# Score products from stacked split parts: two heads in 96 rows, filled by 36 copies a batch

## The chip, the cores and the metric

One core of a Trainium2 chip runs the whole kernel. The metric is the device time of an execution in microseconds, as the median of the runs. Engines by their names in the profile: PE is TensorE (PEld its weight loads), DVE VectorE, ACT ScalarE, POOL GpSimd, SP SyncE, which here only issues transfers (SPq in the trace).

## The reference, cut to what matters

A decoder layer over 64 sequences (batches) of 128 tokens with 256 features, all float32: causal self-attention, a gated cross-attention, and a mixture of 16 experts, each followed by a layer norm. The part concerned is the self-attention with 16 heads of 16 features:

```
q = rope(heads(x @ W_q.T + b_q))
k = rope(heads(x @ W_k.T + b_k))
scores = einsum('bhtd,bhsd->bhts', q, k)
probs = softmax((scores + mask) / sqrt(16), axis=-1)
```

## The kernel before, in words

The program has four parts, one after the other: decoder_attention (self-attention, cross-attention, norms and router for all batches), choose_tokens, run_experts, finish. The change lies in the first.

decoder_attention works through 32 pairs of batches (g, with j = 0 or 1 inside the pair) in a software pipeline written out by hand. Every engine has a body(i), a pass, called for i from -1 to 34, the middle ones in a hardware loop. A pass has eight steps s, one for each unit of four heads of the pair i (unit t = s % 4 of batch j = s // 4). In each step TensorE transposes the probabilities of the unit s (transpose_probs), makes the scores of the unit two steps on (scores), and weighs the values of the unit one step back (weigh_values); between these, the lists under `if s == ...` place the other work: projections of the pair i + 1, output projection of i and i - 1, cross-attention of i - 1 and i - 2, router of i - 3. Engines work in the order in which the lists stand and meet through semaphores (need waits for a count). Bank 5 of PSUM is shared by the projections of q, k and v, their transposes, x1, the normed rows and the router.

Products are made in split form: a float32 operand is kept as a high part rounded to float32r and a low part, the rest, and PASSES = ((0, 0), (0, 1), (1, 0)) names the three products that are summed.

The way of q and k of one batch n = 2g + j: project_qk (PE, line 559) into bank 5; qk_out (DVE, 1086) adds the bias; rope_products_of and rope_sums (POOL, 439 and 450); transpose_qk (PE, 575) back to bank 5; qkT_out (ACT, 903) writes the high part and qkT_low (DVE, 1103) the low part of qkT, which has a buffer for each j (line 116). Then kblocks (SP, 349 to 360) copies the k rows of each head from qkT to kblock, a tile that holds every head's 16 rows in a column block of its own and zeros elsewhere. That takes 16 transfers a batch, SBUF to SBUF, each of 16 rows with two pieces of 512 bytes (16 KB). scores (PE, 591 to 607) multiplies, after a bf16 matmul that writes the causal mask:

```
pe.matmul(bank[t % 2][:], ident_bf[:], mask[:]..., start=True, stop=False)
for k, (a, b) in enumerate(PASSES):
    last = pe.matmul(bank[t % 2][:], qkT[:, j, a, c, :], kblock[:, b, c, h0:h0 + HU, :]..., ...)
```

so the 128 rows of eight heads meet the blocks of four heads, 512 columns, three times a unit. maxima (DVE, 1110), exponentials (ACT, 883) and probs_out (DVE 1119, ACT 895) follow.

SyncE's queue in a pass (body, line 362), in this order: kblocks of (i, 1); the stores of x2 of i - 3; the loads of x for i + 2 (load_x, 326); the load of cT of i - 1; kblocks of (i + 1, 0); the load of xb of i; the stores of logits and normed rows of i - 3. In TensorE's order, the scores of (i + 1, 0) begin in step 6 of pass i, those of (i, 1) in step 2.

Of the kernel before, what the change touches and what calls it, by code (L numbers as in the profile page):

```python
# [50 lines left out]
PASSES = ((0, 0), (0, 1), (1, 0))  # L51

# [11 lines left out]
def decoder_attention(nc, d, x2_dram, rows_dram, logits_dram, probs):  # L64


    with ExitStack() as ctx:
# [48 lines left out]
        qkT = sb("qkT", [P, 2, 2, 2 * DC, T], F32R)  # L116
        kblock = sb("kblock", [P, 2, DC, H // DC, T], F32R)
# [70 lines left out]
        kblock_ready = [sem(f"kblock_ready{c}") for c in range(DC)]  # L188
# [88 lines left out]
        N_FIXED = 9  # L277
# [28 lines left out]
        LAST_PASS = NG + 2  # L306
# [4 lines left out]
        def passes(engine, body):  # L311
            for i in range(-1, FIRST_FULL):
# [12 lines left out]
        def _(sp):  # L325
# [23 lines left out]
            def kblocks(g, j):  # L349
# [12 lines left out]
            def body(i):  # L362
                back = i - 1 if isinstance(i, int) else sp.snap(i - 1)
                kblocks(i, 1)
# [5 lines left out]
                load_x(sp, i + 2, 0)  # L370
                if exists(i - 1):
                    need(sp, xscores_done, G * (i - 1))
                    sp.dma_start(cT_raw[:], d["cT"][:, :, bass.ts(back, GT)]).then_inc(cT_loaded, 16)
                load_x(sp, i + 2, 1)
                kblocks(i + 1, 0)
                if exists(i):

                    need(sp, pre1_ready, G * i)
                    sp.dma_start(xb[:], d["x"][:, bass.ts(i, G), :]).then_inc(x_loaded, 16)
                if exists(i - 3):  # L380
                    need(sp, lgT_ready, i - 2)
                    sp.dma_start(logits_dram[:, bass.ts(i - 3, GT)], lgT[:]).then_inc(lgT_stored, 16)
                    for j in range(G):
                        n = G * (i - 3) + j
                        need(sp, row_ready, n + 1)
                        sp.dma_start(rows_dram[:, bass.ts(n, 1), :], row[:, j:j + 1, :]).then_inc(row_stored[j], 16)
            passes(sp, body)
# [6 lines left out]
        def _(pool):  # L394
# [15 lines left out]
            pool.memset(kblock[:].bitcast(F32), 0.0).then_inc(consts, 1)  # L410
# [111 lines left out]
            def body(i):  # L522
# [3 lines left out]
                split_x(i + 1, 1)  # L526
                rope_products_of(i + 1, 0)
                rope_sums(i + 1, 0)
                split_context(i - 1)
                norm1_root(i - 1, 1)  # L530
                for j in range(G):
                    gate_ends(i - 2, j)
                split_x(i + 2, 0)
                rope_products_of(i + 1, 1)
                rope_sums(i + 1, 1)
                keep_x1(i - 1)
                norm2_roots(i - 2)
                add_bias(i)
            split_x(0, 0)
# [3 lines left out]
        def _(pe):  # L543
# [15 lines left out]
            def project_qk(g, j):  # L559
# [5 lines left out]
                need(pe, v_ready, G * g + j)  # L565
                split_product(bank[5][:], lambda a, c: xT[:, a, c, tok], lambda b, c: wqk[:, b, c, :], DC).then_inc(qk_done, 1)

            def project_v(g, j):
# [3 lines left out]
                need(pe, qkT_ready, G * g + j + 1)  # L572
                split_product(bank[5][:, 0:D], lambda a, c: xT[:, a, c, tok], lambda b, c: wv[:, b, c, :], DC).then_inc(v_done, 1)

            def transpose_qk(g, j):
# [3 lines left out]
                if j == 0:  # L579

                    need(pe, xnT_ready, G * (g - 3))
                else:
                    need(pe, x1T_copied, g - 1)
                    need(pe, lgT_ready, g - 3)
# [6 lines left out]
            def scores(g, j, t):  # L591
# [4 lines left out]
                c = t // (UNITS // DC)  # L596
                h0 = HU * (t % (UNITS // DC))

                need(pe, probs_ready, u - 1)
                if t % (UNITS // DC) == 0:  # L600
                    need(pe, kblock_ready[c], 16 * (H // DC) * (n + 1))
# [60 lines left out]
            def transpose_x1(g):  # L662
# [4 lines left out]
                if exists(g + 2):  # L667
                    need(pe, qkb_ready, G * (g + 3))
                else:
                    need(pe, v_ready, min(N // T, G * (g + 2)))  # L670
                    need(pe, xnT_ready, G * (g - 1))
# [114 lines left out]
            def transpose_xn(g, j):  # L786
# [3 lines left out]
                if exists(g + 4):  # L790
                    need(pe, qkb_ready, G * (g + 4) + 1)
                else:
                    need(pe, v_ready, min(N // T, G * (g + 4)))
# [8 lines left out]
            def router(g, j):  # L802
# [4 lines left out]
                need(pe, x1T_copied, g + 3 if exists(g + 2) else NG)  # L807
# [15 lines left out]
            def body(i):  # L823
# [3 lines left out]
                for s in range(G * UNITS):  # L827
# [3 lines left out]
                    if s == 0:  # L831
                        cross_scores(i - 2, 0)
                        cross_values(i - 2, 1, 0)
                        project_v(i, 1)
                    if s == 1:
                        project_qk(i + 1, 0)
                        transpose_out(i - 1, 1)
                        cross_scores(i - 2, 1)
                        transpose_cross(i - 2, 0)
                    if s == 2:  # L840
                        transpose_heads(i - 1, 1)
                        for j in range(G):
                            transpose_xn(i - 3, j)
                        cross_weigh(i - 2, 0)
                        transpose_cross(i - 2, 1)
                    if s == 3:
                        project_out(i - 1, 1)
                        transpose_qk(i + 1, 0)
                        cross_weigh(i - 2, 1)
                        transpose_mixed(i - 2, 0)  # L850
                    if s == 4:
                        project_v(i + 1, 0)
                        transpose_mixed(i - 2, 1)
                        gate(i - 2, 0)
                        project_qk(i + 1, 1)
                    if s == 5:
                        transpose_out(i, 0)
                        gate(i - 2, 1)
                        transpose_x1(i - 1)
                        features(i - 1, 1)  # L860
                    if s == 6:
                        transpose_heads(i, 0)
                        for j in range(G):
                            router(i - 3, j)
                        cross_values(i - 1, 0, 1)
                        features(i - 1, 0)
                        router_T(i - 3)
                    if s == 7:
                        cross_values(i - 1, 1, 1)
                        cross_values(i - 1, 0, 0)  # L870
                        project_out(i, 0)
                        transpose_qk(i + 1, 1)
# [3 lines left out]
        def _(act):  # L876
# [26 lines left out]
            def qkT_out(g, j):  # L903
# [126 lines left out]
            def body(i):  # L1030
                for s in range(G * UNITS):
# [3 lines left out]
                    if isinstance(i, int) and i == 0 and s == 0:  # L1035
                        fold_out()
                    if s == 2:
                        cross_probs_out(i - 2, 0)
                    if s == 3:
                        cross_probs_out(i - 2, 1)  # L1040
                    if s == 4:
                        mixed_out(i - 2, 1)
                        mixedT_out(i - 2, 0)
                    exponentials(*unit(i, s + 1))
# [6 lines left out]
                    if s == 2:  # L1051
                        cross_exponentials(i - 2, 1)
                        heads_out(i - 1, 1)
                        for j in range(G):
                            xnT_out(i - 3, j)
                    if s == 3:
                        mixed_out(i - 2, 0)
                        qkT_out(i + 1, 0)
                    if s == 4:
                        out_evacuate(i, 0)  # L1060
                        mixedT_out(i - 2, 1)
                    if s == 5:
                        gate_tanh(i - 2, 0)
                        x1T_out(i - 1)
                        features_out(i - 1, 1)
                    if s == 6:
                        heads_out(i, 0)
                        gate_tanh(i - 2, 1)
                        features_out(i - 1, 0)
                        logitsT_out(i - 3)  # L1070
                    if s == 7:
                        for j in range(G):
                            router_exponentials(i - 3, j)
                        qkT_out(i + 1, 1)
# [4 lines left out]
        def _(dve):  # L1079
# [23 lines left out]
            def qkT_low(g, j):  # L1103
                if not exists(g):
                    return
                need(dve, qkT_high, G * g + j + 1)
                dve.tensor_tensor(qkT[:, j, 1].rearrange("p c t -> p (c t)"), bank[5][:],
                                  qkT[:, j, 0].rearrange("p c t -> p (c t)").bitcast(F32), ALU.subtract).then_inc(qkT_ready, 1)
# [182 lines left out]
            def body(i):  # L1291
                for s in range(G * UNITS):
# [5 lines left out]
                    if s == 0:  # L1298
                        qkT_low(i, 1)
                        values_out(i - 2, 0, 0)  # L1300
                    if s == 4:
                        mixedT_low(i - 2, 0)
                    if s % 2 == 0:
                        probs_out(*unit(i, s))
                    maxima(*unit(i, s + 2))
                    if s == 0:
                        cross_maxima(i - 2, 0)
                        norm1_stats(i - 1, 0)
                        values_out(i - 2, 1, 0)
                        v_out(i, 1)  # L1310
                    if s == 1:
                        qk_out(i + 1, 0)
                        normalise_heads(i - 1, 1)
                        cross_maxima(i - 2, 1)
                        for j in range(G):
                            rms_norm(i - 3, j)
                        norm1(i - 1, 0)
                    if s == 2:
                        heads_low(i - 1, 1)
                        cross_reciprocal(i - 2, 0)  # L1320
                    if s == 3:
                        norm1_stats(i - 1, 1)
                        cross_reciprocal(i - 2, 1)
                        qkT_low(i + 1, 0)
                    if s == 4:
                        v_out(i + 1, 0)
                        norm1(i - 1, 1)
                        mixedT_low(i - 2, 1)
                        gate_out(i - 2, 0)
                    if s == 5:  # L1330
                        qk_out(i + 1, 1)
                        normalise_heads(i, 0)
                        gate_out(i - 2, 1)
                        x1T_low(i - 1)
                        gate_and_stats(i - 2, 0)
                    if s == 6:
                        heads_low(i, 0)
                        for j in range(G):
                            router_maximum(i - 3, j)
                        values_out(i - 1, 0, 1)  # L1340
                        gate_and_stats(i - 2, 1)
                    if s == 7:
# [3 lines left out]
                        for j in range(G):  # L1346
                            router_probs(i - 3, j)
# [809 lines left out]
```

## Time and profile before

| | us |
|---|---|
| median of 3 runs (2018.15 to 2027.05) | 2021.79 |
| the profiled execution | 2026.59 |
| its span, first to last instruction | 2024.8 |
| TensorE busy | 1705.5 (84%) |
| VectorE busy | 1472.0 (73%) |
| ScalarE busy | 968.6 (48%) |
| GpSimd busy | 1077.9 (53%) |

The profile is of one execution. Attention takes the first two thirds of the span, the choice of tokens a short stretch of about 150 us, and the experts the rest. Shares over the whole span mix these stages. Busy times are of overlapping instructions taken together; a matmul's own duration is longer than the distance from it to the next, because they are pipelined.

### The profile page before, as it was taken

To read this page: it belongs to the slowest core of one execution; us is meant where nothing else is said; L and a number is where in the kernel's file an instruction comes from. 1 tells how busy PE (TensorE), PEld (TensorE's weight loads), DVE (VectorE), ACT (ScalarE), POOL (GpSimd) and SP (SyncE) were. 2 spreads that over 40 slices of the span, in tenths; PEclk is the share of its full clock that TensorE was granted. 3 is DMA by queue.
4 is the path that set the end of the run, shared out by engine and by line. 5 is a ranking of instruction groups with operands and counts; after the bars stand their busy time and mean duration, and the time that the engine had idled before them with its cause. 6 is when DMAs were issued, how large, how long until landed. Compare 5 with 4: busy or idle time off the path is not lost. (4 is left out here: it accounts for less than half of the span.)

```text
span 2024.8 us, 42549 instructions
## 1 busy us (share of the span) xinstructions
PE 1705.5 (84%) x12597; PEld 1421.9 (70%) x12722; DVE 1472.0 (73%) x3489; ACT 968.6 (48%) x2607; POOL 1077.9 (53%) x1468
## 2 busy tenths in 40 slices
PE   5899999999999999999999999961145989999960
PEld 4687877787778777877787777851144878888850
DVE  2567777777777777777777777757894777777745
ACT  1555555555555555555555555530023434433316
POOL 3545555555555555555555555320007888888833
PEclk8999999999999999999999999985577999999985
DMA  3112111111111111111111111100004544444418
GB/s 105 45 32 57 41 44 45 55 41 44 45 55 41 44 45 55 41 44 45 55 41 44 45 55 36 46 28 28 0 3 145 132 122 123 122 128 128 130 23 332
DMA packets 134563, 136.14 MB, mean 67 GB/s; under 512 B 34081, under 2 KB 119969, under 8 KB 128753
## 3 DMA queue, kind: packets, MB, share of 16 engines
q1 hardware_dynamic: 118448, 109.80, 17.8%
q0 software_dynamic: 14336, 17.35, 5.0%
q10 hardware_dynamic: 1728, 8.39, 1.0%
q8 instruction: 24, 0.39, 0.1%
q14 instruction: 27, 0.21, 0.0%
HBM read 83.95 MB, written 34.70 MB: 59 GB/s over the span
## 5 line engine op out<-in xcount | busy, mean ns | idle before, releaser
L891 ACT ACTIVATE probs_a<-bank,nmax 128x128 f32<-128x128 f32 x1024 | 290.3, 371 | 45.7 <-DVE nmax L1116 45.6
L605 PE MATMUL bank<-kblock,qkT 128*128 128x512 f32 x768 | 269.1, 459 | 0.8 <-DMA kblock<-qkT 0.8
L1116 DVE TENSOR_REDUCE nmax<-bank 128x4 f32<-128x512 f32 x256 | 175.3, 685 | 98.7 <-PE bank L605 96.5
L1861 PE MATMUL cbank<-xeT,w 128*128 128x512 f32 x768 | 196.8, 415 | 29.8 <-ACT h_full L1915 24.3
L1915 ACT ACTIVATE h_full<-cbank,b 128x512 f32<-128x512 f32 x128 | 88.1, 688 | 235.9 <-PE cbank L1861 180.4
L1861 PEld LDWEIGHTS cbank<-xeT,w 128*128 128x128 f32 x768 | 150.6, 199 | 71.1 <-ACT h_full L1915 30.5
L1878 PE MATMUL cbank<-w,h 128*128 128x256 f32 x1536 | 184.3, 280 | 0.6 <-DVE h L1959 0.6
L1878 PEld LDWEIGHTS cbank<-w,h 128*128 128x128 f32 x1536 | 181.1, 188 | 1.9 <-DVE h L1959 1.0
L605 PEld LDWEIGHTS bank<-kblock,qkT 128*128 128x128 f32 x768 | 146.4, 191 | 20.6
L620 PE MATMUL bank<-ident,probs_a 128*128 128x128 f32 x1024 | 156.6, 276 | 0.7 <-DVE wxv L1188 0.6
L447 POOL TENSOR_TENSOR by_cos<-qkb,rope_cos 128x512 f32<-128x512 f32 x64 | 81.7, 1276 | 108.3 <-DVE qkb L1092 108.3
L269 POOL TENSOR_TENSOR pool_pad<-eps_col 1x1 f32<-1x1 f32 x128 | 29.1, 227 | 195.9 <-DMA cT_raw<-in_cT 168.2
L620 PEld LDWEIGHTS bank<-ident,probs_a 128*128 128x128 f32 x1024 | 118.1, 141 | 11.3 <-DVE wxv L1188 0.7
L1813 POOL DMA_INDIRECT x_rows<-y,scatter_rows x64 | 107.5, 1680 | 18.1 <-issue 18.1
L552 PE MATMUL bank<-wqk,xT 128*128 128x512 f32 x384 | 105.9, 412 | 12.3 <-DVE wv L1084 10.4
L1957 DVE CAST h<-h_full 128x512 fp32r<-128x512 f32 x128 | 87.9, 687 | 38.4 <-ACT h_full L1915 38.0
L901 ACT ACTIVATE probs_T<-bank 128x512 f32<-128x512 f32 x128 | 76.4, 597 | 76.2 <-PE bank L620 76.2
L552 PE MATMUL bank<-wg,mixedT 128*128 128x256 f32 x768 | 109.0, 292 | 1.2 <-DVE mixedT L1225 1.1
L634 PE MATMUL bank<-probs_T,v_aug 128*32 128x128 f32 x2048 | 109.0, 285 | 0.0
L634 PEld LDWEIGHTS bank<-probs_T,v_aug 128*32 128x32 f32 x2048 | 40.4, 108 | 92.8 <-issue 92.3
L552 PEld LDWEIGHTS bank<-wg,mixedT 128*128 128x128 f32 x768 | 97.4, 192 | 1.9 <-DVE mixedT L1225 1.9
L502 POOL TENSOR_TENSOR rrms<-mv,eps_col 128x2 f32<-128x2 f32 x32 | 6.2, 194 | 171.7 <-DVE mv L1251 171.7
(266 smaller groups left out, 4453.6 us busy)
## 6 DMA issues: line engine op xcount, KB each, us to landing
w_raw<-in_w SPq DMA_DIRECT2D x32, 1024.0 KB
kblock<-qkT SPq DMA_DIRECT2D x1024, 16.0 KB, 1.8
normed_rows<-row SPq DMA_DIRECT2D x64, 136.0 KB, 1.7
xT_raw<-in_xT SPq DMA_DIRECT2D x64, 128.0 KB, 2.7
xb<-in_x SPq DMA_DIRECT2D x32, 256.0 KB, 2.8
cT_raw<-in_cT SPq DMA_DIRECT2D x32, 256.0 KB, 3.2
x_rows<-x SPq DMA_DIRECT2D x64, 128.0 KB, 1.7
total_d<-x_rows SPq DMA_DIRECT2D x6, 1024.0 KB, 15.6
```

What stands on the lines that cost most here:

```text
L447: pool.tensor_tensor(by_cos[:], v, rope_cos[:].unsqueeze(2).to_broadcast(both), ALU.mult).then_inc(rope_products, 1)
L552: last = pe.matmul(out, stationary(a, c), moving(b, c), start=(k == 0 and c == 0), stop=(k == len(PASSES) - 1 and c == chunks - 1))
L605: last = pe.matmul(bank[t % 2][:], qkT[:, j, a, c, :], kblock[:, b, c, h0:h0 + HU, :].rearrange("p h k -> p (h k)"), start=False, stop=(k ...
L620: last = pe.transpose(bank[2][:, h * T:(h + 1) * T], probs_a[:, t, h], ident[:])
L634: last = pe.matmul(bank[3 + j][2 * HD * h:2 * HD * (h + 1), t * T:(t + 1) * T], v_aug[:, j, HU * t + h, :], probs_T[:, t % 2, h], start=Tr ...
L891: last = act.activation(probs_a[:, t, h], bank[t % 2][:, h * T:(h + 1) * T], ACT.Exp, bias=nmax[:, UNITS * j + t, h:h + 1])
L1116: dve.tensor_reduce(out=nmax[:, UNITS * j + t], in_=bank[t % 2][:].rearrange("p (h k) -> p h k", h=HU), axis=AX_X, op=ALU.max, negate=True ...
L1813: pool.indirect_dma_start(sum_all, bass.IndirectOffsetOnAxis(ap=scatter_rows[:, k, q:q + 1], axis=0), y[:, k, q], None, compute_op=ALU.add ...
L1861: last = pe.matmul(bank[m % 2][:], w1[:, k, a, c, m * P:(m + 1) * P], xeT[:, b, c, :], start=(s == 0 and c == 0), stop=(s == 2 and c == DC ...
L1878: last = pe.matmul(bank[5 + q % 2][:, 0:D], h[:, k, a, m, q * P:(q + 1) * P], w2[:, k, b, m, :], start=(s == 0 and m == 0), stop=(s == 2 a ...
L1915: act.activation(h_full[:, m % 2], bank[m % 2][:], ACT.Gelu, bias=b1[:, k, m:m + 1]).then_inc(gelu_ready, 1)
L1957: dve.tensor_copy(h[:, k, 0, m], h_full[:, m % 2]).then_inc(h_high, 1)
```

## The change

The scores of two heads are made by one matmul with a contraction of 96 rows: the three products of PASSES lie under each other, 32 rows (two heads of 16) for each. A tile qstack holds q (for each of 8 tiles of two heads: the high, high and low parts), a tile kstack k (high, low, high), where each of the two heads has its own column block and zeros in the other's rows. Both have a buffer for each j; rows 96 to 127 stay zero. spread takes the place of kblocks: for each of the three parts, 4 transfers of 32 rows for q and 8 of 16 rows for k, each with two pieces of 512 bytes a row, 36 a batch. qkT loses its buffer for each j, so qkT_out now waits until all transfers of the batch before have landed. scores waits, at the first unit of a batch, for all 36 transfers of it. The two spreads of a pair stand in SyncE's order where kblocks of (i + 1, 0) stood and at the end. project_qk and the x loads start a pass earlier (FIRST_PASS is -2), and steps are moved in the lists of all engines: the router's transposes and products from steps 2 and 6 to 0 to 2, transpose_qk of (i + 1, 0) from step 3 to 2 and of (i + 1, 1) from 7 to 5, project_qk of (i + 1, 0) from step 1 to step 7 of the pass before, rms_norm from step 1 to step 7 of the pass before, and waits on bank 5 that go with that.

```diff
-        qkT = sb("qkT", [P, 2, 2, 2 * DC, T], F32R)
-        kblock = sb("kblock", [P, 2, DC, H // DC, T], F32R)
+        qkT = sb("qkT", [P, 2, 2 * DC, T], F32R)
+        qstack = sb("qstack", [P, 2, TILES, T], F32R)
+        kstack = sb("kstack", [P, 2, 2, TILES, T], F32R)
...
+            def spread(g, j):
...
                 need(sp, qkT_ready, n + 1)
-                for c in range(DC):
-
-                    need(sp, scores_ready, UNITS * (n - 1) + UNITS // DC * (c + 1))
-                    for h in range(H // DC):
-                        rows = slice(HD * h, HD * (h + 1))
-                        sp.dma_start(kblock[rows, :, c, h, :].bitcast(F32), qkT[rows, j, :, DC + c, :].bitcast(F32)).then_inc(kblock_ready[c], 16)
+                for part, (a, b) in enumerate(PASSES):
+                    at = part * PAIR
+                    for h in range(ROWSETS):
+                        rows = slice(h * PAIR, (h + 1) * PAIR)
+                        tiles = qstack[at:at + PAIR, j].rearrange("r (c h) t -> r h c t", h=ROWSETS)
+                        sp.dma_start(tiles[:, h].bitcast(F32), qkT[rows, a, 0:DC, :].bitcast(F32)).then_inc(stacked[j][part], 16)
+                    for h in range(ROWSETS):
+                        for x in range(2):
+                            rows = slice(h * PAIR + x * HD, h * PAIR + (x + 1) * HD)
+                            tiles = kstack[at + x * HD:at + (x + 1) * HD, j, x].rearrange("r (c h) t -> r h c t", h=ROWSETS)
+                            sp.dma_start(tiles[:, h].bitcast(F32), qkT[rows, b, DC:2 * DC, :].bitcast(F32)).then_inc(stacked[j][part], 16)
...
+                if t == 0:
+                    for part in range(len(PASSES)):
+                        need(pe, stacked[j][part], 16 * STACK_COPIES * (g + 1))
...
-                for k, (a, b) in enumerate(PASSES):
-                    last = pe.matmul(bank[t % 2][:], qkT[:, j, a, c, :], kblock[:, b, c, h0:h0 + HU, :].rearrange("p h k -> p (h k)"),
-                                     start=False, stop=(k == len(PASSES) - 1))
+                for k in range(2):
+                    tile = 2 * t + k
+                    last = pe.matmul(bank[t % 2][:, k * 2 * T:(k + 1) * 2 * T], qstack[:, j, tile, :],
+                                     kstack[:, j, :, tile, :], start=False, stop=(k == 1))
...
-                need(act, scores_ready, UNITS * (n - 1))
+                for part in range(len(PASSES)):
+                    need(act, stacked[1 - j][part], 16 * STACK_COPIES * (g + j))
                 need(act, qkT_done, n + 1)
-                act.activation(qkT[:, j, 0].rearrange("p c t -> p (c t)"), bank[5][:], ACT.Copy).then_inc(qkT_high, 1)
+                act.activation(qkT[:, 0].rearrange("p c t -> p (c t)"), bank[5][:], ACT.Copy).then_inc(qkT_high, 1)
```

The lists of ScalarE after the change, around the two qkT_out: step 2 has cross_probs_out, the exponentials, logitsT_out, heads_out, the cross exponentials and the router exponentials; step 3 begins with qkT_out of (i + 1, 0); step 6 has features_out and then qkT_out of (i + 1, 1) ahead of its exponentials. TensorE's step 2 has, behind its three unit steps, transpose_cross, router_T, transpose_heads, cross_weigh and transpose_qk of (i + 1, 0), which waits for lgT_ready of logitsT_out. VectorE's qkT_low stands at the head of steps 3 and 6.

## Rows read from the trace of the kernel before

**Rows 1.** The page: busy tenths of TensorE in 40 slices of the span.

```profile
PE   5899999999999999999999999961145989999960
```

**Rows 2.** Windows, the middle of the attention stage; after the times: clock, DMA share, GB/s.

```profile
300.00:1150.00 850.00, 821.54 (x6425) 673.65 (x6508) 660.77 (x1575) 490.85 (x1533) 456.88 (x735) 1.00 0.17 46
```

**Rows 3.** SyncE's instructions by tile, 300 to 1200 us: ns min/median/max, first and last start.

```profile
L360 SPq DMA_DIRECT2D kblock<-qkT x707: 585/593/679, 307.8 to 1199.9; - x177
...
DMA to landing us min/median/max: 1.8/1.8/1.9
...
L369 SPq DMA_DIRECT2D x_rows<-x x44: 337/345/353, 318.4 to 1169.3; - x44
...
L373 SPq DMA_DIRECT2D cT_raw<-in_cT x22: 598/599/600, 320.6 to 1170.9; - x22
...
L379 SPq DMA_DIRECT2D xb<-in_x x22: 432/433/434, 336.6 to 1186.9; - x22
```

**Rows 4.** Timeline of SyncE's queue in one pass: start, length, what.

```profile
712.70 10.30 SPq L360 DMA_DIRECT2D kblock<-qkT  x16
...
725.45 0.60 SPq L373 DMA_DIRECT2D cT_raw<-in_cT  x1
...
729.37 11.90 SPq L360 DMA_DIRECT2D kblock<-qkT  x16
```

**Rows 5.** Timeline of TensorE, from step 6 of one pass to step 2 of the next.

```profile
740.76 1.05 PE L605 MATMUL bank<-kblock,qkT 128*128 128x512 f32 x3
...
749.55 0.87 PE L552 MATMUL bank<-wo,headsT 128*128 128x256 f32 x6
750.26 0.60 PE L588 MATMUL bank<-ident,roped 128*128 128x128 f32 x4
...
757.31 1.68 PE L552 MATMUL bank<-wqk,xT 128*128 128x512 f32 x6
758.82 0.60 PE L644 MATMUL bank<-ident,outT 128*128 128x128 f32 x4
...
760.15 0.38 PE L756 MATMUL bank<-ident,xprobs 128*128 128x128 f32 x2
...
760.84 1.05 PE L605 MATMUL bank<-kblock,qkT 128*128 128x512 f32 x3
761.82 0.43 PE L634 MATMUL bank<-probs_T,v_aug 128*32 128x128 f32 x8
```

**Rows 6.** Timeline of ScalarE, the steps that lie around qkT_out.

```profile
721.41 0.39 ACT L966 ACTIVATE xprobs<-bank,xbias 128x128 f32<-128x128 f32 x1
...
722.21 0.38 ACT L926 ACTIVATE headsT<-bank 128x256 fp32r<-128x256 f32 x1
...
724.62 0.38 ACT L976 ACTIVATE xprobs_T<-bank 128x256 f32<-128x256 f32 x1 [0.42 <-PE bank L756]
724.91 1.14 ACT L891 ACTIVATE probs_a<-bank,nmax 128x128 f32<-128x128 f32 x4
...
727.72 0.60 ACT L910 ACTIVATE qkT<-bank 128x512 fp32r<-128x512 f32 x1 [0.44 <-PE bank L588]
...
746.44 0.37 ACT L1028 ACTIVATE lgT<-bank 16x256 f32<-16x256 f32 x1
...
748.20 0.29 ACT L1021 ACTIVATE lexp<-lg,lmax 128x16 f32<-128x16 f32 x1
```

**Rows 7.** The opening: a window with its granted clock, and TensorE's timeline in it.

```profile
46.00:52.00 6.00, 5.40 (x21) 4.87 (x22) 2.70 (x7) 2.30 (x9) 0.41 (x2) 0.50 0.06 14
...
48.30 1.84 PE L605 MATMUL bank<-kblock,qkT 128*128 128x512 f32 x3
```

**Rows 8.** Timelines of GpSimd and of SyncE's queue at the start.

```profile
3.91 3.50 POOL L410 MEMSET kblock<- 128x4096 f32 x1
...
20.70 38.24 SPq L360 DMA_DIRECT2D kblock<-qkT  x32
```

**Rows 9.** Timeline of TensorE, step 2 of pass 31, the last pair's second batch.

```profile
1285.97 1.04 PE L605 MATMUL bank<-kblock,qkT 128*128 128x512 f32 x3
```

More of the change, by code:

```diff
@@ L51 @@
 PASSES = ((0, 0), (0, 1), (1, 0))
+TILES = H // 2
+PAIR = 2 * HD
+ROWSETS = P // PAIR
 VW = D + 2
@@ L311, in passes @@
         def passes(engine, body):
-            for i in range(-1, FIRST_FULL):
+            for i in range(FIRST_PASS, FIRST_FULL):
                 body(i)
@@ L409, in _ @@
             pool.memset(v_aug[:, :, :, HD:HD + 1], 1.0).then_inc(consts, 1)
-            pool.memset(kblock[:].bitcast(F32), 0.0).then_inc(consts, 1)
+            pool.memset(kstack[:].bitcast(F32), 0.0).then_inc(consts, 1)
+            pool.memset(qstack[:].bitcast(F32), 0.0).then_inc(consts, 1)
             pool.memset(wxv[:, :, :, :, D:VW].bitcast(F32), 0.0).then_inc(consts, 1)
@@ L571, in project_v @@
                 tok = slice(j * T, (j + 1) * T)
-                need(pe, qkT_ready, G * g + j + 1)
+                if j == 0:
+                    need(pe, qkb_ready, G * (g + 1))
+                elif exists(g + 1):
+                    need(pe, qkb_ready, G * (g + 1) + 1)
+                else:
+                    need(pe, qkT_ready, G * (g + 1))
                 split_product(bank[5][:, 0:D], lambda a, c: xT[:, a, c, tok], lambda b, c: wv[:, b, c, :], DC).then_inc(v_done, 1)
@@ L831, in body @@
                     if s == 0:
+                        project_v(i, 1)
                         cross_scores(i - 2, 0)
                         cross_values(i - 2, 1, 0)
-                        project_v(i, 1)
+                        for j in range(G):
+                            transpose_xn(i - 3, j)
                     if s == 1:
-                        project_qk(i + 1, 0)
                         transpose_out(i - 1, 1)
                         cross_scores(i - 2, 1)
+                        for j in range(G):
+                            router(i - 3, j)
@@ L1036, in body @@
                         fold_out()
+                    if s == 1:
+                        for j in range(G):
+                            xnT_out(i - 3, j)
                     if s == 2:
@@ L1039, in body @@
                     if s == 3:
-                        cross_probs_out(i - 2, 1)
+                        qkT_out(i + 1, 0)
+                        mixed_out(i - 2, 0)
                     if s == 4:
-                        mixed_out(i - 2, 1)
                         mixedT_out(i - 2, 0)
+                    if s == 5:
+                        mixedT_out(i - 2, 1)
+                    if s == 6:
+                        features_out(i - 1, 1)
+                        qkT_out(i + 1, 1)
+                    if s == 7:
+                        features_out(i - 1, 0)
                     exponentials(*unit(i, s + 1))
@@ L1051, in body @@
                     if s == 2:
+                        logitsT_out(i - 3)
+                        heads_out(i - 1, 1)
                         cross_exponentials(i - 2, 1)
-                        heads_out(i - 1, 1)
                         for j in range(G):
-                            xnT_out(i - 3, j)
+                            router_exponentials(i - 3, j)
                     if s == 3:
-                        mixed_out(i - 2, 0)
-                        qkT_out(i + 1, 0)
+                        cross_probs_out(i - 2, 1)
                     if s == 4:
                         out_evacuate(i, 0)
-                        mixedT_out(i - 2, 1)
+                        mixed_out(i - 2, 1)
                     if s == 5:
@@ L1298, in body @@
                     if s == 0:
-                        qkT_low(i, 1)
+                        qk_out(i + 1, 0)
                         values_out(i - 2, 0, 0)
+                    if s == 3:
+                        qkT_low(i + 1, 0)
                     if s == 4:
+                        qk_out(i + 1, 1)
                         mixedT_low(i - 2, 0)
+                    if s == 6:
+                        qkT_low(i + 1, 1)
                     if s % 2 == 0:
@@ L1323, in body @@
                         cross_reciprocal(i - 2, 1)
-                        qkT_low(i + 1, 0)
+                        for j in range(G):
+                            router_probs(i - 3, j)
                     if s == 4:
```

106 lines of the change are left out of this document (44 added, 62 removed).

## The prediction

> **What bounds the kernel now.** I read the page first for the shares by slice, then one window of the attention stage, then the durations and the timeline of SyncE's queue, and last the timelines of TensorE and ScalarE in the steps that the change touches. The page shows TensorE at nine tenths in nearly every slice of the first two thirds of the span [rows 1]. In the middle of that stage TensorE is busy 821.5 of 850 us, VectorE 660.8 (78%), ScalarE 58%, the transfer engines 17%, with the clock granted in full, that is at 2.4 GHz [rows 2]. So TensorE sets the pace there, and the pace is regular: the load of xb returns 22 times from 336.6 to 1186.9 us, so a pass (two batches, eight steps) takes 850.3 / 21 = 40.5 us [rows 3].
>
> What is easily overlooked is the queue of SyncE. One kblock copy keeps it for 593 ns (585 to 679 over 707 copies) [rows 3], and the next starts some 50 ns later: 16 copies take 10.30 us from the first start to the last end, so one starts every (10.30 - 0.593) / 15 = 0.647 us [rows 4]. The price is not one of bytes: the load of cT, 16 times as large and with one side contiguous, also takes 599 ns, a load contiguous on both sides 433, a store of plain 128 rows 345 [rows 3]. Two batches now take about 22 us of a 40.5 us pass; the queue has room, and the copies of one batch hide beside other work because qkT has a buffer for each of the two batches.
>
> **What the change takes away.** Three matmuls of 512 columns for a unit of four heads become two of 256. Six of 512 columns take 758.82 - 757.31 = 1.51 us, 0.25 each, six of 256 columns 750.26 - 749.55 = 0.71 us, 0.12 each; a unit's 761.82 - 760.84 = 0.98 us is three of 0.25 and 0.22 for the mask [rows 5]. A unit saves 0.755 - 0.24 = 0.515 us, a pass of eight units 4.1, the 32 pairs 132 us, all of it on the engine that sets the pace. If nothing else came in, the pass would be 36.4 us; VectorE's 78% of 40.5 is 31.5, so TensorE would still be the bound and the kernel would take 2021.8 - 132 = 1890 us.
>
> **What it adds.** A batch now needs 36 copies instead of 16. Each has 16 or 32 rows with a contiguous source and a destination in two pieces per row, the form of the cT load (599 ns) seen from the other side; between 345 and 679 ns I take 593, that of the same queue's SBUF to SBUF copies. From the first start to the last landing a batch then takes 35 x 0.647 + 1.8 (start to landing [rows 3]) = 24.45 us. The bytes are not the trouble: 0.75 MB a batch instead of 0.25 adds 1 MB to a pass, on engines that are busy 17%.
>
> Second, qkT is single now. qkT_out of a batch waits for all 36 copies of the batch before, and scores waits for all 36 of its own. This makes a ring: copies of batch 0, qkT_out, qkT_low, copies of batch 1, qkT_out, qkT_low, copies of batch 0 of the next pair. No two of its links overlap, and the time of a pass can't be less than the ring's.
>
> The link from batch 0 to batch 1: TensorE's transposes are done before it waits in step 6, ScalarE and VectorE have qkT_out and qkT_low near the head of step 6, so it costs what it costs now: from the start of qkT_out at 727.72 to SyncE's first copy at 729.37, 1.65 us, and 0.1 for the wait itself [rows 4, 6], 1.75.
>
> The link from batch 1 to the next pair is longer, because engines issue in order. TensorE waits in step 2 ahead of transpose_cross, and ScalarE waits for that transpose ahead of everything it has in steps 2 and 3. When the copies land, TensorE does the scores (0.22 for the mask, 0.24), weigh_values (0.43) and transpose_cross (0.38) [rows 5], 1.27 us, or about 2.1 after a pause: between 46 and 52 us the granted clock is 0.50, that is 1.2 GHz, after TensorE had waited in the kernel's opening, and three score matmuls take 1.84 us instead of 1.04 to 1.05 [rows 5, 7]. Then ScalarE: cross_probs_out 0.38, the four exponentials 1.14, logitsT_out 0.37, heads_out 0.38, the cross exponentials 0.80, two router exponentials 0.3 each, in all 3.7, less some 0.3 where they overlap, 3.4 [rows 6]. Transpose_qk needs lgT_ready and falls inside that. With 0.1 for the wake-up and 1.65 for the handover to SyncE the link is 2.1 + 0.1 + 3.4 + 1.65 = 7.2 us; the bounds are 5 (clock in full, queues nearly empty) and 9.
>
> The ring is 2 x 24.45 + 1.75 + 7.2 = 57.85 us a pass, against 40.5. TensorE's work between the two waits doesn't reach it: from the scores of step 6 to those of step 2 it takes 760.84 - 740.76 = 20.1 us now [rows 5], 18 with the savings of four steps, and the ring leaves 26.2. So the 132 us turn into idle time of TensorE and bring nothing.
>
> **What costs nothing.** All moved steps (transposes and router ahead, rope and x split reordered on GpSimd, the new bank-5 waits) stand under the roughly 20 us a pass in which TensorE now waits; should the ring be shorter than I think, they count again, by some tenths. On SyncE, the x2 stores, the two x loads and the cT load are queued behind the copies of batch 1, and logits, rows and xb behind those of batch 0: about 2.5 us (two at 345 ns, three at 0.6) [rows 3, 4] and 1.5 us, which fit beside the 7.2 link and nearly beside the 1.75 one; cT lands some 5 us after the copies, while its features come in step 5. The memset of qstack, half of kblock's 3.50 us [rows 8], delays the first projection by 0.7, as TensorE waits there for weights as well.
>
> **The sum.** The first copies start at 20.7 now [rows 8], 21.4 then. Batch 0 of pair 0 has landed at 45.9, batch 1 at 72.1, batch 1 of pair 31 after 31 more rings, 31 x 57.85 = 1793.4, less 6.6 for the first three passes, where the cross attention and router work in the long link is missing: 1858.9. The same point of before is the scores at 1285.97 [rows 9], with 2024.8 - 1286.0 = 738.8 us behind it; I take off 2 for the shorter scores. Span 1858.9 + 736.8 = 2595.7; outside the span lie 2026.59 - 2024.8 = 1.8, together 2597.5. The profiled execution is 4.8 us above the median of the runs, so the forecast against that median is **2593 us**, 28% slower.
>
> A rule of the Trainium skill speaks the other way here ("DMA: Bandwidth & Descriptors", section "Issuing engines are not separate DMA queues"): the time on the sequencer to initiate a transfer "is usually small relative to the DMA itself". By it the copies would hide and the sum would be the 1890 us above; the rows, with 0.6 us of issue for 1.8 us to landing, do not bear it out for copies this small. It is the first rival below, taken to its end.
>
> **Rivals.** *Cheap issue* (not slower): the form of the new copies costs the queue far less than 593 ns. The ring equals today's pass when 70 x + 3.6 + 8.95 = 40.5, at x = 0.40 us from start to start. The cheapest transfer on the queue, 345 ns and a gap of 50 [rows 3], lies just there and would give 40.2 a pass, 2028 us in all; below it the time falls towards 1890. Against it: every transfer with a strided side is near 600. I give it 1 in 100 for no change and 2 for faster.
>
> *The queue alone*: the handovers hide, and only SyncE's occupation counts, 72 x 0.647 + some 4.7 for the rest = 51.3 a pass, 2593 - 31 x 6.55 = 2390 us. The single qkT speaks against it: 5 in 100.
>
> *Cold TensorE*: the pauses hold the clock at 1.2 GHz throughout. With the factor 1.84 / 1.05 = 1.75 the 18 us between step 6 and step 2 become 31.5 and pass the ring's 26.2: 5.3 us more a pass, 2593 + 31 x 5.3 = 2757 us. For it: the low level in the opening [rows 7]. Against it: where the work is dense the stage runs at the upper level throughout [rows 2], and dense work remains between the pauses. 8 in 100.
>
> **How the numbers follow.** The forecast has the other 84 in 100. Its own bounds: 31 x (5 - 7.2) = -68 and +56 from the long link; from the spacing, which a stretch with one wait in it puts at (11.90 - 0.593) / 15 = 0.754 [rows 4] and which may be 0.635 at best (the shortest copy of 585 and the gap): 31 x 70 x 0.012 = -26, and at 0.69, between the two, +93. I take 2470 to 2720, which leaves out the three rivals, 16 in 100 together. Half a percent, 10 us, is what a measurement of this kernel can tell from no change: slower 0.97, same 0.01, faster 0.02.
>
> **What would show it.** SyncE nearly always issuing, each copy about 0.6 us; a pass of 58 us; TensorE with two pauses a pass ending on the copies, in steps 6 and 2, about 8 and 11 us; its busy time down by some 130 us, its share near 60%; qkT_out the head of ScalarE's waits. The forecast falls if a copy holds the queue for less than 0.4 us, if copies of both batches are under way at once, or if TensorE stays without pauses.

## The result and the profile after

The changed kernel takes 2579.28 us (2575.81 to 2582.44) against 2021.37 us of the kernel before beside it: a ratio of 1.2756, interval 1.2722 to 1.2789. The forecast was 2593 us in 2470 to 2720. The profiled execution has a span of 2576.3 us.

First the page of the changed kernel: TensorE's tenths by slice, and two of the costliest groups; behind the second bar stand the idle time before them and what ended it.

```profile
PE   4457667766776677667766766776651359999980
...
L619 PE MATMUL bank<-mask,ident_bf 128*128 128x512 bf16 x256 | 111.4, 435 | 530.3 <-DMA kstack<-qkT 530.3
...
L927 ACT ACTIVATE qkT<-bank 128x512 fp32r<-128x512 f32 x64 | 37.8, 590 | 438.5 <-DMA kstack<-qkT 422.9
```

The nines of [rows 1] are sixes and sevens, over a stage that is some 550 us longer. TensorE stands 530 us ahead of the mask matmul that opens the scores of a batch (L619), until the copies have landed; ScalarE stands 423 us for the same copies ahead of qkT_out. The same window as in [rows 2] shows every engine with less to do in a given time, and the transfer engines at 20%:

```profile
300.00:1150.00 850.00, 592.13 (x4520) 506.86 (x4519) 424.13 (x1125) 340.38 (x1095) 312.97 (x525) 0.84 0.20 51
```

SyncE's instructions by tile, 300 to 1200 us, which answer to [rows 3]:

```profile
L370 SPq DMA_DIRECT2D kstack<-qkT x758: 585/593/1617, 307.8 to 1200.0; - x190
L365 SPq DMA_DIRECT2D qstack<-qkT x380: 585/597/1323, 305.1 to 1196.2; - x190
...
DMA to landing us min/median/max: 1.8/1.8/3.1
...
L397 SPq DMA_DIRECT2D xb<-in_x x16: 363/363/372, 331.5 to 1185.9; - x16
```

A copy costs the queue 593 or 597 ns, as the kblock copies did. The load of xb returns every (1185.9 - 331.5) / 15 = 56.96 us, where it was 40.5. The queue's timeline over one pass shows where these go:

```profile
705.31 2.65 SPq L365 DMA_DIRECT2D qstack<-qkT  x4
...
723.29 5.05 SPq L370 DMA_DIRECT2D kstack<-qkT  x8
728.72 0.37 SPq L389 DMA_DIRECT2D logits<-lgT  x1
...
731.08 2.55 SPq L365 DMA_DIRECT2D qstack<-qkT  x4
...
748.95 5.05 SPq L370 DMA_DIRECT2D kstack<-qkT  x8
...
762.11 2.66 SPq L365 DMA_DIRECT2D qstack<-qkT  x4
```

36 copies run from 705.31 to 728.34, one every (23.03 - 0.593) / 35 = 0.641 us. The last one started at 727.75 and landed by 1.8 later, at 729.55; the next batch starts at 731.08. So the short link, from batch 0 to batch 1, is 1.53 us. In the same way the second batch has landed at 755.2 and the next pair starts at 762.11: the long link is 6.9 us. With 24.24 us from the first start to the last landing of a batch, 2 x 24.24 + 1.53 + 6.9 = 56.9 us, the pass. TensorE and ScalarE in the same pass:

```profile
729.69 0.58 PE L619 MATMUL bank<-mask,ident_bf 128*128 128x512 bf16 x1 [11.32 <-DMA kstack<-qkT]
729.72 0.99 PE L623 MATMUL bank<-kstack,qstack 128*128 128x256 f32 x2
...
734.80 0.58 PE L623 MATMUL bank<-kstack,qstack 128*128 128x256 f32 x2
735.31 0.43 PE L652 MATMUL bank<-probs_T,v_aug 128*32 128x128 f32 x8
...
745.30 0.65 PE L816 MATMUL bank<-ident,row 128*128 128x128 f32 x4 [1.92 <-DVE v_aug L1120]
...
755.39 0.59 PE L619 MATMUL bank<-mask,ident_bf 128*128 128x512 bf16 x1 [3.91 <-DMA kstack<-qkT]
```

```profile
757.71 0.38 ACT L993 ACTIVATE xprobs_T<-bank 128x256 f32<-128x256 f32 x1 [8.84 <-PE bank L774]
...
760.78 0.57 ACT L927 ACTIVATE qkT<-bank 128x512 fp32r<-128x512 f32 x1
```

Two pauses a pass end on the copies, 11.3 us in step 6 and 3.9 us in step 2. Behind the second, ScalarE goes from cross_probs_out at 757.71 without a gap through everything it has ahead of qkT_out at 760.78: that is the long link. The two score matmuls take 0.99 us right behind a pause and 0.58 five us later. Four windows show the clock (behind the five busy times): the end of a pause, the work behind it, later work, and a stretch with the next pause in it.

```profile
327.50:330.00 2.50, 0.00 (x0) 0.00 (x0) 0.00 (x0) 0.00 (x0) 0.00 (x0) 0.50 0.11 25
330.00:340.00 10.00, 9.44 (x63) 8.39 (x64) 5.11 (x12) 5.59 (x18) 3.45 (x8) 0.66 0.30 83
340.00:352.00 12.00, 10.08 (x88) 8.69 (x86) 8.66 (x26) 3.61 (x13) 4.94 (x9) 1.00 0.16 36
352.00:357.00 5.00, 0.11 (x2) 0.00 (x0) 1.80 (x5) 0.00 (x0) 1.01 (x2) 0.69 0.11 25
```

At the end of the pause the clock is granted at half (0.50), 1.2 GHz; of the 10 us of work that follow part runs at the low level (0.66 in the mean), before the clock is at 2.4 GHz (1.00).

### The profile page after: what moved, and what is told of

Its sections match the earlier page's. It is cut to its first block and busy times, and to the rows that moved or that the text cites. A ratio compares the mean times of both kernels' runs of the same rounds, so it can differ in the third digit from the quotient of the medians.

```text
span 2576.3 us, 43455 instructions
## 1 busy us (share of the span) xinstructions
PE 1714.2 (67%) x12466; PEld 1471.4 (57%) x12466; DVE 1385.8 (54%) x3489; ACT 947.8 (37%) x2607; POOL 1052.5 (41%) x1469
## 5 line engine op out<-in xcount | busy, mean ns | idle before, releaser
L619 PE MATMUL bank<-mask,ident_bf 128*128 128x512 bf16 x256 | 111.4, 435 | 530.3 <-DMA kstack<-qkT 530.3
L619 PEld LDWEIGHTS bank<-mask,ident_bf 128*128 128x128 bf16 x256 | 25.6, 100 | 544.0 <-issue 542.3
L1127 DVE TENSOR_TENSOR qkT<-bank,qkT 128x512 fp32r<-128x512 f32 x64 | 44.3, 692 | 436.7 <-ACT qkT L927 436.7
L927 ACT ACTIVATE qkT<-bank 128x512 fp32r<-128x512 f32 x64 | 37.8, 590 | 438.5 <-DMA kstack<-qkT 422.9
L623 PE MATMUL bank<-kstack,qstack 128*128 128x256 f32 x512 | 177.8, 434 | 0.0
L273 POOL TENSOR_TENSOR pool_pad<-eps_col 1x1 f32<-1x1 f32 x128 | 23.9, 187 | 297.4 <-DMA cT_raw<-in_cT 297.2
L638 PEld LDWEIGHTS bank<-ident,probs_a 128*128 128x128 f32 x1024 | 126.4, 146 | 10.5 <-ACT probs_T L917 0.7
L652 PE MATMUL bank<-probs_T,v_aug 128*32 128x128 f32 x2048 | 124.9, 322 | 0.0
L623 PEld LDWEIGHTS bank<-kstack,qstack 128*128 128x128 f32 x512 | 114.5, 224 | 13.4
L993 ACT ACTIVATE xprobs_T<-bank 128x256 f32<-128x256 f32 x64 | 24.6, 385 | 260.4 <-PE bank L774 260.4
```

The source lines that it names most:

```text
L623: last = pe.matmul(bank[t % 2][:, k * 2 * T:(k + 1) * 2 * T], qstack[:, j, tile, :], kstack[:, j, :, tile, :], start=False, stop=(k == 1))
L638: last = pe.transpose(bank[2][:, h * T:(h + 1) * T], probs_a[:, t, h], ident[:])
L652: last = pe.matmul(bank[3 + j][2 * HD * h:2 * HD * (h + 1), t * T:(t + 1) * T], v_aug[:, j, HU * t + h, :], probs_T[:, t % 2, h], start=Tr ...
```

## The experiments

My theory was that the count of copies on one queue sets the pass, through the ring of two spreads and two links. Rivals: bytes or transfer engines; the form of the copy; the single qkT; the moved steps or the 96-row matmuls themselves.

**Fewer bytes, same count.**

```diff
-sp.dma_start(tiles[:, h]..., qkT[rows, a, 0:DC, :]...)
+sp.dma_start(tiles[:, h, :, 0:T // 4]..., qkT[rows, a, 0:DC, 0:T // 4]...)
```

(and k likewise)

> The changed kernel with its 36 two-piece copies, but each piece only 32 of the 128 columns (it leaves out the copying of three quarters of q and k, so the scores are of incomplete data). If the count of copies on the queue sets the time, nothing changes: 2579 us within 0.5%, 0.64 us from copy to copy. If bytes or the transfer engines had a part, the time falls: with a quarter of the bytes by up to a few hundred us.

One run: 2574.69 us, 0.2% below the change, with 593 and 596 ns a copy. The window of the stage shows what a quarter of the copies' bytes did:

```profile
300.00:1150.00 850.00, 590.24 (x4469) 505.63 (x4527) 425.71 (x1125) 339.72 (x1095) 312.80 (x525) 0.84 0.13 31
```

The transfer engines fall from 20% to 13%, the rate from 51 to 31 GB/s, and the time stays. So bytes have no part in it that this run can show.

**Another form of copy.** The tiles lie in the order (h c) instead of (c h), so that a copy is one run of 1 KB a row on both sides.

```diff
-tiles = qstack[at:at + PAIR, j].rearrange("r (c h) t -> r h c t", h=ROWSETS)
+tiles = qstack[at:at + PAIR, j, DC * h:DC * (h + 1), :].rearrange("r c t -> r (c t)")
...
-tile = 2 * t + k
+c, h = divmod(2 * t + k, ROWSETS)
+tile = DC * h + c
```

> The changed kernel with the eight tiles of qstack and kstack in another order, so that each of the 36 copies is one run of 1 KB a row on both sides; same bytes, same count, same waits. If the queue's price hangs on the form of the copy (345 ns and a gap of 50, as the plain store), the ring is 2 x (35 x 0.39 + 1.8) + 8.4 = 39.3 us and the kernel comes to about 2030 us. If every copy costs the queue 0.64 us whatever its form, it stays at 2579.

2560.58 us, ratio to before 1.2643 (1.262 to 1.2667). The queue's rows by tile:

```profile
L370 SPq DMA_DIRECT2D kstack<-qkT x768: 576/589/1303, 307.1 to 1198.4; - x192
L365 SPq DMA_DIRECT2D qstack<-qkT x384: 537/590/1708, 304.5 to 1193.3; - x192
```

589 instead of 593: my idea that the price hangs on the number of pieces was wrong. A copy from SBUF to SBUF costs 0.59 us with one piece a row, with two, and with pieces of 128 bytes. The spacing falls from 0.641 to 0.633 us, and 72 x 0.008 us over 32 pairs is about the 19 us by which the time fell.

**Two buffers of qkT.** qkT gets its buffer for each j again, and lgT moves into the free end of the staging tile to make room.

```diff
-need(act, stacked[1 - j][part], 16 * STACK_COPIES * (g + j))
+need(act, stacked[j][part], 16 * STACK_COPIES * g)
```

> The changed kernel with a qkT buffer for each batch of the pair again, so that qkT_out no longer waits for the copies of the batch before; everything else as changed. If the queue alone were the bound (rival), a pass would take 72 x 0.641 + 4.5 = 50.7 us instead of 57.0: about 2385 us. The theory of the ring says that only the short link opens (copies of batch 1 right behind those of batch 0, some 1 us a pass), since the long link is made by the order of work on ScalarE and TensorE, which still wait in step 2 for the copies: about 2545 us, 30 to 60 below the change.

2561.95 us, ratio 1.2659 (1.2636 to 1.2681): 17 us below the change, less than I expected. The queue:

```profile
712.91 5.05 SPq L370 DMA_DIRECT2D kstack<-qkT  x8
718.34 0.37 SPq L389 DMA_DIRECT2D logits<-shared  x1
...
720.50 2.55 SPq L365 DMA_DIRECT2D qstack<-qkT  x4
...
738.38 5.04 SPq L370 DMA_DIRECT2D kstack<-qkT  x8
...
751.52 2.65 SPq L365 DMA_DIRECT2D qstack<-qkT  x4
```

From the last end of batch 0 to the first copy of batch 1 it is 720.50 - 717.96 = 2.54 us instead of 731.08 - 728.34 = 2.74: the logits, row and xb transfers stand there anyway. These 0.2 us a pass make only some 6 of the 17 us. Most of the rest comes from the first passes, where SyncE has no logits and rows to send between the two batches and the short link does open: the load of xb of pass 4 starts at 322.3 instead of 331.5 us. The long link stays, 8.1 us from end to start as before. So the single qkT is not what makes the ring; the order of work behind TensorE's wait in step 2 is.

**Both edits together.**

> Both edits together: a qkT buffer for each batch and copies that are one run a row. A spread takes 35 x 0.39 + 1.8 = 15.5 us. From qkT_out in step 3 to the scores of step 6 TensorE has about 13.5 us of work at full clock, so a stall of 2 to 4 us stays there, and none in step 2: a pass of 39 to 40 us, 1990 to 2030 us, little better than the contiguous copies alone. If the two edits simply removed the bound, it would be the 36.4 us of TensorE's own work and about 1890 us.

2543.15 us, ratio 1.2563 (1.2542 to 1.2584), 36 below the change, the sum of the two; the expectation fell with the form's price.

**Copies by halves**, on top of both edits: 18 copies for units 0 and 2 first, then 18 for units 1 and 3.

```diff
-if t == 0:
-    for part in range(len(PASSES)):
-        need(pe, stacked[j][part], 16 * STACK_COPIES * (g + 1))
+if t < 2:
+    need(pe, stacked[j][t], 16 * STACK_COPIES * (g + 1))
```

> The kernel of the run with both edits, with the copies of a batch ordered by halves: first the 18 that hold the heads of units 0 and 2, then the 18 of units 1 and 3, a semaphore for each half, and the scores of unit 0 wait for the first half alone. The long link then runs beside the second half of the copies, and nothing is left of the ring but the queue: 72 x 0.633 + 4.7 = 50.3 us a pass, about 2370 to 2390 us, SyncE issuing nearly without a pause. The rival, that the engines' order and not the queue holds the pass, gives no change against 2543.

2417.36 us, ratio 1.1955 (1.1936 to 1.1973). Now the queue alone is left:

```profile
714.56 1.22 SPq L370 DMA_DIRECT2D kstack<-qkT  x2
716.16 0.35 SPq L389 DMA_DIRECT2D logits<-shared  x1
716.70 0.86 SPq L393 DMA_DIRECT2D normed_rows<-row  x2
717.82 0.36 SPq L397 DMA_DIRECT2D xb<-in_x  x1
718.28 0.54 SPq L366 DMA_DIRECT2D qstack<-qkT  x1
```

```profile
L397 SPq DMA_DIRECT2D xb<-in_x x18: 354/356/368, 300.2 to 1187.5; - x18
```

Between 300 and 1150 us SyncE waits for nothing that the profile shows; the longest gap of the pass is 0.65 us, ahead of the x2 stores at 741.60, and xb returns every (1187.5 - 300.2) / 17 = 52.2 us. I had 50.3: the other transfers with their address instructions take 52.2 - 72 x 0.633 = 6.6 us a pass, not 4.7.

**A second queue.** ScalarE issues the 12 copies of the third part.

```diff
+act.dma_start(tiles[:, h].bitcast(F32), qkT[rows, a, 0:DC, :].bitcast(F32)).then_inc(stacked[j][2], 16)
```

(4 for q and 8 for k, behind step 3's and step 6's lists)

> The changed kernel with the 12 copies of the third part issued by ScalarE, right behind step 3's and step 6's other work, the 24 others by SyncE as before. If the issue on one queue is the bound, a spread falls to 23 x 0.641 + 1.8 = 16.5 us, the ring to 2 x 16.5 + 8.4 = 41.5, and with ScalarE held for 7.7 us at a time some 42 to 47 us a pass: 2110 to 2270 us. If the transfers share one generator behind both queues (rival), 36 copies take as long as ever: about 2580 us.

One run: 2409.95 us, neither of the two forecasts. The timelines of ScalarE's queue and of SyncE's:

```profile
741.59 0.59 ACTq L938 DMA_DIRECT2D qstack<-qkT  x1
...
744.16 5.14 ACTq L943 DMA_DIRECT2D kstack<-qkT  x8
...
741.14 2.66 SPq L365 DMA_DIRECT2D qstack<-qkT  x4
...
751.57 5.05 SPq L370 DMA_DIRECT2D kstack<-qkT  x8
```

ScalarE's two largest waits, 300 to 1150 us (in total, times, longest), both end on its own issuing:

```profile
ACT shared L988 <- issue: 114.5, 16, 7.2
ACT mixedT L1031 <- issue: 104.9, 16, 6.6
```

The two queues do work side by side: SyncE's 24 copies take 15.5 us (741.14 to 756.62) while ScalarE issues 12 in 7.7, at 0.64 each. That answers the rival. The Trainium skill ("DMA: Bandwidth & Descriptors", "Issuing engines are not separate DMA queues") says that issuing from several engines at once saves only the time to initiate the transfers. The trace agrees, and here that time was the cost. But ScalarE starts nothing that stands behind the copies in its list until they are issued; only work listed ahead of them still ran beside the first ones. features_out and mixedT_out wait 114.5 and 104.9 us over 16 passes, 13.7 a pass, and TensorE behind them: it stands up to 4.5 us at a time for each.

**A third of the copies.**

> The changed kernel with the copies of the first part alone, 12 a batch (it leaves out the copies of the second and third part, so that the scores hold only the product of the high parts); the matmuls, the waits for the first part and the single qkT stay. A spread takes 11 x 0.641 + 1.8 = 8.9 us and fits beside the other work: by the theory the pass is TensorE's 36.4 us and the time about 1890 to 1930 us. If the matmuls of 96 rows or the moved steps cost more than was saved, it is 2020 or above.

One run: 1957.98 us. The loads of xb:

```profile
L397 SPq DMA_DIRECT2D xb<-in_x x24: 357/358/453, 317.7 to 1196.8; - x24
```

That is a pass of (1196.8 - 317.7) / 23 = 38.2 us. Below the kernel before, so neither the matmuls nor the moved steps eat the gain; but above the 1890 to 1930 expected. TensorE's waits in the stage (in total, times, longest) name the rest; its largest is ahead of the transposes of the normed rows:

```profile
PE bank L816 <- DVE v_aug L1120: 42.1, 22, 1.9
```

**By way of DRAM.** One store of qkT, then for each part one load for q and two for k, each gathering the four row sets along its free dimension: 10 transfers instead of 36. qkT stays single, but qkT_out now waits for the store alone; the tiles lie in the order (h c).

```diff
+sp.dma_start(qk_dram[j], qkT[:].rearrange("p a c t -> p a (c t)").bitcast(F32)).then_inc(stored[j], 16)
+need(sp, stored[j], 16 * (g + 1))
 for part, (a, b) in enumerate(PASSES):
     at = part * PAIR
+    rows = qk_dram[j].rearrange("(h r) a n -> r h a n", h=ROWSETS)
+    sp.dma_start(qstack[at:at + PAIR, j].rearrange("r (h c) t -> r h (c t)", h=ROWSETS).bitcast(F32), rows[:, :, a, 0:DC * T]).then_inc(stacked[j][part], 16)
+    for x in range(2):
+        sp.dma_start(kstack[at + x * HD:at + (x + 1) * HD, j, x].rearrange("r (h c) t -> r h (c t)", h=ROWSETS).bitcast(F32), rows[x * HD:(x + 1) * HD, :, b, DC * T:2 * DC * T]).then_inc(stacked[j][part], 16)
...
-for part in range(len(PASSES)):
-    need(act, stacked[1 - j][part], 16 * STACK_COPIES * (g + j))
+need(act, stored[1 - j], 16 * (g + j))
```

> The same two tiles filled by way of DRAM: one store of qkT (128 rows of 4 KB) into a scratch tensor, and behind its landing nine loads, one for q and two for k of each part, since a load may gather the four row sets of a part along the free dimension: 10 transfers on the queue instead of 36, qkT free again when the store has landed. From qkT_low to the last landing about 0.4 + 3 + 9 x 0.6 + 2.6 = 11.4 us, as long as TensorE's work from step 3 to step 6. If the queue was the whole cost of the change, TensorE is the bound again, at 36.4 to 39 us a pass: 1890 to 1980 us, below both kernels. If something else in the change costs (the moved steps, the weights loaded for 256 columns), it stays above 2020.

1955.83 us, ratio 0.9669 (0.9655 to 0.9682): faster than the kernel before and the changed one. The queue's rows by tile:

```profile
L367 SPq DMA_DIRECT2D qstack<-qk_rows x141: 325/426/437, 310.7 to 1192.6; - x141
L370 SPq DMA_DIRECT2D kstack<-qk_rows x282: 417/427/442, 311.1 to 1193.5; - x141
```

And its timeline, the store and the first load of one batch:

```profile
728.07 0.34 SPq L362 DMA_DIRECT2D qk_rows<-qkT  x1
730.75 0.34 SPq L367 DMA_DIRECT2D qstack<-qk_rows  x1
```

The store has landed in 2.7 us, a load costs the queue 0.43, and the last of the nine lands about 3.0 us after its start. In the stage TensorE never waits for a landing; its largest wait is the same 42.1 us for v_out as with a third of the copies, and the pass is the same 38.2 us. This run changes the count of transfers, the price of each and the wait of qkT_out at once; the run with a third of the copies, which keeps the price of a copy and lets qkT_out wait for the copies, has the same pass, so fewer copies alone are enough for it. The window of the stage, and TensorE around one such wait:

```profile
300.00:1150.00 850.00, 791.81 (x6627) 685.44 (x6715) 656.52 (x1666) 503.35 (x1633) 476.62 (x780) 0.99 0.35 103
...
755.68 0.65 PE L818 MATMUL bank<-ident,row 128*128 128x128 f32 x4 [1.91 <-DVE v_aug L1121]
...
756.64 0.75 PE L625 MATMUL bank<-kstack,qstack 128*128 128x256 f32 x2
```

The wait costs more than its 1.9 us: from 756.2 to 760.4 us the granted clock was 0.59, and the score matmuls took 0.75 us instead of 0.58.

**v_out first.** On top of the way by DRAM:

```diff
+v_out(i, 1)
 cross_maxima(i - 2, 0)
 norm1_stats(i - 1, 0)
-v_out(i, 1)
```

> The kernel that fills the stacks by way of DRAM, with one step moved on VectorE: in step 0, v_out of (i, 1) ahead of the cross maxima and the norm's statistics instead of behind them. In the kernel by way of DRAM, TensorE stands 1.9 us in each pass in step 0 until v_out has freed bank 5 for the transposes of the normed rows (a step that the change moved there). If this wait is what holds the pass at 38.2 us instead of the 36.4 of TensorE's own work, the pass falls to 36.5 to 37.2 and the time to 1895 to 1925 us. If VectorE is the bound behind it (rival), the wait turns up at another place and the time stays at 1956.

1923.52 us, ratio 0.9493 (0.9472 to 0.9514). The window of the stage:

```profile
300.00:1150.00 850.00, 807.66 (x6811) 697.53 (x6900) 718.72 (x1711) 519.84 (x1670) 494.13 (x801) 1.00 0.36 107
```

The largest of TensorE's waits that is left in it, and the same one in the run before:

```profile
PE bank L565 <- DVE qkb L1113: 36.2, 46, 0.9
...
PE bank L565 <- DVE qkb L1113: 10.0, 22, 0.5
```

The pass is read from the address instruction right ahead of each load of xb, in the loop, where the passes are alike (the last load, at 1197.1 us, comes early, behind the loop):

```profile
L398 SPq MOVE xb<-in_x x23: 29/29/29, 313.6 to 1131.1; - x23
```

TensorE is at 95% again and at full clock, and a pass takes (1131.1 - 313.6) / 22 = 37.2 us; VectorE is at 85%. The pass is 1.1 us shorter. Of that 0.8 is wait: 42.1 and 10.0 us were 2.3 a pass, and the 36.2 that are left are 1.6. So the rival is right in part, for the wait for VectorE's qkb has grown. The other 0.3 is TensorE's own time, 791.81 / 850 x 38.2 = 35.6 us a pass and now 807.66 / 850 x 37.2 = 35.3, at a clock of 1.00 instead of 0.99. This is the fastest version of these runs.

## Why the prediction was right, and where it was not

*The price of a copy and the ring.* Taken at 0.647 us from copy to copy, measured 0.641; the links taken at 1.75 and 7.2, measured 1.53 and 6.9; the pass 57.85, measured 56.96. The first copies start at 21.41 us, as forecast. The scores of the last batch 1 start at 1838.15 us instead of 1858.9, 21 us earlier. 31 passes shorter by 0.9 us would give 28; the first passes, for which the forecast had taken 6.6 us off, were not that short: from 98.7 to 331.5 us the load of xb returned every 58.2 us. The rest of the kernel takes 738.1 us against 736.8 forecast. So the span is 19 us below the forecast 2595.7; that the median is only 14 below is luck, for the 4.8 us taken off for its distance from the profiled execution have the other sign here (2578.13 us profiled, 2579.28 in the median).

*The cause of the ring.* "Second, qkT is single now" was given as what makes it. The run with two buffers shows that this was worth 0.2 us a pass in the queue; the ring is made by the long link, which the order of ScalarE's and TensorE's lists makes. The size was right, the name of the cause was half wrong. The same holds for the argument against "the queue alone", that the single qkT speaks against it: with two buffers a pass still takes (1173.3 - 322.3) / 15 = 56.7 us. The small chance was right for another reason, the long link.

*The gain taken away.* 132 us of TensorE's time was the forecast, 4.1 a pass, from 0.515 us a unit. A unit's two score matmuls with their mask take 735.31 - 734.80 = 0.51 us at full clock where it was 0.98, so that a unit saves 0.47 and a pass 3.8. TensorE's busy time bears that out: 821.54 / 850 x 40.5 = 39.1 us a pass before, 35.3 with v_out first. Over the whole span it falls from 1705.5 to 1588 us with v_out first, 118 less, and by 113 and 114 in the two runs with the 1.9 us wait (1592 by way of DRAM, 1591 with a third of the copies).

*TensorE's busy time in the changed kernel* was to fall by 130 us; it is 1714.2. The step that failed is that, but for 0.8 us in the long link, I counted the pauses as idle time and nothing else: with the clock at 1.2 GHz behind each, the matmuls that are left take longer, and 0.84 is granted in the mean where it was 1.00. TensorE is busy 592.13 / 850 x 56.96 = 39.7 us a pass for the work that takes 35.3 with v_out first. For the same reason, and for the 1.9 us in front of L816, the pause in step 2 is 3.9 us and not the 26.2 - 18 = 8 of the sum. (The signs in the prediction name "steps 6 and 2, about 8 and 11 us"; by its own sum the 8 belong to step 2, and step 6 has 11.3.) The margin by which TensorE's work was to fall short of the ring was thus smaller than I gave. The rival of the cold clock didn't come true, but it was nearer: of the 25.7 us between the two waits all but 3.9 were taken.

*What costs nothing.* The moved steps were put at "some tenths" should the cover go. With the cover gone they cost more: with a third of the copies the pass was 38.2 us and not 36.4, and moving v_out ahead took 38.2 to 37.2 and 32 us off the time.

*The rivals.* "Cheap issue" rested on the form of the copy and fell with the contiguous copies. "The queue alone", 51.3 us a pass and 2390 us, is a kernel that can be built: the run by halves, 52.2 and 2417.

## What to carry to other kernels

Count the transfers on a queue and multiply by the queue's own time for one, for the pass in which they fall: 72 x 0.64 us was more than the whole pass of 40.5 us, while the transfer engines stood at 17% before and 20% after. Where rows have to change partitions, a detour through DRAM can be cheaper than direct copies, as here (1955.83 against 2579.28 us), since one load gathers what took four copies from SBUF. A pause costs more than its length where the clock falls with it: here 39.7 us of busy time a pass for 35.3 us of work. A step whose cost is covered by a stall should be costed a second time without it, for the day on which the stall is removed.

## What the runs showed of the hardware that was not expected

A copy from SBUF to SBUF held the queue for 589 to 597 ns whether a row was one run of 1 KB, two of 512 bytes or two of 128 bytes, and 16 or 32 rows made no difference. The loads from DRAM with four runs of 1 KB a row held it for 426 and 427 ns, though the loads of x and cT, with two runs a row over 128 rows, cost about 540 to 660. What sets this price was not settled by these runs.
